# Layer 2's four-head attention: two heads side by side in the array's columns, softmax sums apart

## The chip, the cores and the metric

The kernel runs on one core of one Trainium2 chip. The metric is the device time of one execution in microseconds. "Before" was run three times.

## The reference

The program is a graph network of four layers, each with a graph part and a feed-forward part; it has 3125 nodes of 256 features. The change touches the first attention of layer 2's graph part (four heads of 64 features). For an edge from source s to target d:

```python
h = (x @ W).reshape(n, H, C)                      # H = 4, C = 64
es = jnp.einsum('nhc,hc->nh', h, a_src)[src]
ed = jnp.einsum('nhc,hc->nh', h, a_dst)[dst]
e = jax.nn.leaky_relu(es + ed, negative_slope=0.2)
m = jax.ops.segment_max(e, dst, num_segments=n)
p = jnp.exp(e - m[dst])
z = jax.ops.segment_sum(p, dst, num_segments=n)
alpha = p / z[dst]
out = jax.ops.segment_sum(h[src] * alpha[:, :, None], dst, num_segments=n)
```

## The kernel before

The kernel handles the graph densely. A table in HBM holds, for each pair of source and target node, how often the edge occurs (`counts`). Nodes are padded to 25 tiles of 128. `attend_heads` computes scores for source tile by target tiles as full blocks, takes their exponential and multiplies by the counts, so that absent edges vanish; a product with the features then sums over sources.

`gat` (line 1778) calls `attend_heads` (line 1303) twice in the program: for layer 0's feed-forward part (`l0f_gat`, four heads of 4 features, so a width of 5 with the column of ones; this is the branch called `slim`) and for layer 2 (`l2g_a`, four heads of 64 features, width 65, the other branch). The diff leaves what `slim` does as it was.

The work is cut in rounds, spans, batches and units. A round is a pair of heads (`per = 2`), and there are two. A span is up to four target tiles, 512 columns: seven spans a round, the last of them with one tile (128 columns). In the text spans are counted 0 to 13; 6 and 13 are those of one tile. A batch is one of the 25 source tiles of a span for both heads; a unit is one head of a batch. So the stage has 350 batches and 700 units.

For each unit, in this order:

- TensorE: a score product in bf16 with 6 rows into one of five PSUM buffers `z` (line 1430, at row position 32h), and after ScalarE's bend a second one with 9 rows that adds the rest (line 1439, at row position 64 + 32h).
- ScalarE: `Relu` with a scale on `z` (line 1487), and later `Exp` from `z` into a ring `p` of 12 SBUF buffers (line 1498; the ring lies in the space `all_x`).
- VectorE: the exponential, limited to 1, times the counts (line 1547).
- TensorE: the sum product (line 1450), fp32, 128 sources by the head's 64 features and a column of ones, times `p`. It accumulates over the 25 batches of the span in `acc`, one PSUM bank for each head. Row 64 of it is the softmax sum. In the trace each fp32 product is two records (two passes).

TensorE's queue runs a loop over batches b: score products of b, second score products of b-1, sum products of b-4 (`lag = 4`). At the first batch of a new span the sum product waits until ScalarE has copied that head's accumulator away (`flatten`, line 1475). TensorE then transposes the copy (`turn_back`, line 1415), once for each head, at the 4th and the 7th batch of the next span; the second of these waits until VectorE has used the first. VectorE adds a small number to the sums, takes the reciprocal and multiplies (`finish`, lines 1528, 1531, 1535), in three parts after set units (16 to 18 and 22 to 24 of the span).

VectorE has one more task in the stage, the "looks" (line 1516): a maximum over a row of 3200 sources, one for each target tile and head, by which the scores of the coming span are shifted. There are 100; 12 of them are done ahead of the stage, and 88 are spread over the units. GpSimd turns their results into columns (`cols`) that TensorE transposes (line 1406) and ScalarE copies (line 1466) before the span begins.

SyncE loads counts and mask rows ahead of their use. The order on each engine is written out by hand, with semaphores between the engines.

## Time and profile before

| | |
|---|---|
| median of three runs | 5538.3 us (5535.16 to 5543.15) |
| the profiled execution | 5540.65 us |
| its span | 5538.5 us |
| TensorE busy | 4345.2 us (78%) |
| VectorE busy | 3239.0 us (58%) |
| ScalarE busy | 2114.2 us (38%) |
| GpSimd busy | 1233.8 us (22%) |
| sum products of the stage (line 1450) | 644.6 us busy |
| VectorE's products of the stage (line 1547) | 405.0 us busy |
| exponentials and bends of the stage (1498, 1487) | 353.7 and 344.3 us busy |

The share over the whole span says little about one stage, as the stages have different limits. The stage of the change lies from 3035 to 3862 us. In the rows below, PE is TensorE's matmuls, PEld its weight loads, DVE VectorE, ACT ScalarE, POOL GpSimd, SPq the queue of SyncE. A merged line of the timeline such as "1.93 PE ... x4" is four instructions that follow or overlap each other in 1.93 us. The arrow in brackets names what ended the idle time before the instruction. "PEclk" is the granted clock of TensorE as a share of its full speed.

### The profile page before, as it was taken

What the parts mean: (1) busy time and instruction counts of PE and PEld (TensorE: products, weight loads), DVE (VectorE), ACT (ScalarE), POOL (GpSimd) and SP (SyncE); (2) the same over time, 40 slices, a digit from 0 to 9 for tenths busy, and PEclk for the clock granted to TensorE, in tenths of its full rate; (3) what the DMA queues carried; (4) which work ended last, traced back from release to release, by engine and by line L of the source; (5) the groups of instructions that cost most, each with busy time, mean ns of one, the idle gap of its engine ahead of it and who ended that gap; (6) DMA issues with size and microseconds to landing.
All of it is one profiled execution on the core that took longest, in us unless ns stands there. A gap on an engine that the chain in (4) does not pass through costs nothing. (4 is left out here: it accounts for less than half of the span.)

```text
span 5538.5 us, 59101 instructions
## 1 busy us (share of the span) xinstructions
PE 4345.2 (78%) x18690; PEld 2859.3 (52%) x18690; DVE 3239.0 (58%) x6093; ACT 2114.2 (38%) x4158; POOL 1233.8 (22%) x1488
## 2 busy tenths in 40 slices
PE   1447559976874989799997998999697596989677
PEld 1335447763114767677774223223576464757466
DVE  7867461126977479621115998995797245453533
ACT  0003232125881055422223887888455111021322
POOL 1577777700300010000000112110011210000055
PEclk9968789996877999889998998999899698999889
DMA  8205441144535655400002443443453334644077
GB/s 347 121 1 177 138 146 49 39 142 161 167 107 180 211 187 190 115 1 0 0 0 87 152 160 126 160 160 95 158 192 113 122 111 138 200 145 152 24 211 216
DMA packets 453232, 720.19 MB, mean 130 GB/s; under 512 B 113846, under 2 KB 255538, under 8 KB 446940
## 3 DMA queue, kind: packets, MB, share of 16 engines
q1 hardware_dynamic: 402124, 674.29, 36.6%
q0 software_dynamic: 31152, 22.08, 1.6%
q10 hardware_dynamic: 19680, 20.48, 1.2%
q8 instruction: 132, 2.16, 0.2%
q14 instruction: 144, 1.18, 0.1%
HBM read 587.11 MB, written 134.25 MB: 130 GB/s over the span
## 5 line engine op out<-in xcount | busy, mean ns | idle before, releaser
L1450 PE MATMUL l2g_a_agg_acc<-all_x,l2g_a_h 128*65 128x512 f32 (+1 forms) x1400 | 644.6, 585 | 23.8 <-ACT l2g_a_agg_flat L1475 21.1
L428 POOL DMA_INDIRECT table<-first_count,first_cell x416 | 451.6, 1085 | 283.8 <-DVE first_cell L376 148.8
L1547 DVE SCALAR_TENSOR_TENSOR all_x<-all_x,l2g_a_agg_counts 128x512 f32<-128x512 f32 (+1 forms) x700 | 405.0, 627 | 121.5 <-ACT all_x L1498 121.2
L1487 ACT ACTIVATE l2g_a_agg_z<-l2g_a_agg_z 128x512 f32<-128x512 f32 (+1 forms) x700 | 344.3, 538 | 141.2 <-PE l2g_a_agg_z L1430 115.9
L2030 DVE SCALAR_TENSOR_TENSOR all_x<-l1f_moe_py,l1f_gate,all_x 128x256 f32 x200 | 96.7, 484 | 439.8 <-PE l1f_moe_py L1987 439.8
L1498 ACT ACTIVATE all_x<-l2g_a_agg_z 128x512 f32<-128x512 f32 (+1 forms) x700 | 353.7, 569 | 0.1
L883 PE MATMUL l3g_agg_acc<-l3g_agg_halves,l3g_agg_exact 128*128 128x512 f32 x1250 | 304.2, 398 | 51.7 <-DVE l3g_agg_exact L936 46.7
L1450 PEld LDWEIGHTS l2g_a_agg_acc<-all_x,l2g_a_h 128*65 128x65 f32 x1400 | 169.6, 144 | 284.9 <-issue 205.2
L2014 ACT ACTIVATE l1f_moe_hid<-l1f_moe_ph,l1f_vec 128x640 f32<-128x640 f32 x160 | 141.3, 883 | 417.2 <-PE l1f_moe_ph L2001 417.2
L1681 PE MATMUL l1g_gat_agg_acc<-l1g_gat_h,l1g_gat_agg_p 128*128 128x257 f32 x1250 | 282.3, 386 | 21.1 <-DVE l1g_gat_agg_p L1768 14.2
L1681 PE MATMUL l2g_b_agg_acc<-l2g_b_h,l2g_b_agg_p 128*128 128x257 f32 x1250 | 283.4, 387 | 19.6 <-DVE l2g_b_agg_p L1768 12.8
L883 PEld LDWEIGHTS l3g_agg_acc<-l3g_agg_halves,l3g_agg_exact 128*128 128x128 f32 x1250 | 237.4, 191 | 114.2 <-DVE l3g_agg_exact L936 47.9
L428 POOL DMA_INDIRECT table<-all_count,all_cell x256 | 255.4, 998 | 86.8 <-issue 83.7
L1681 PEld LDWEIGHTS l2g_b_agg_acc<-l2g_b_h,l2g_b_agg_p 128*128 128x128 f32 x1250 | 237.9, 193 | 62.6 <-DVE l2g_b_agg_p L1768 20.1
L1681 PEld LDWEIGHTS l1g_gat_agg_acc<-l1g_gat_h,l1g_gat_agg_p 128*128 128x128 f32 x1250 | 236.7, 192 | 63.9 <-DVE l1g_gat_agg_p L1768 21.9
L2110 DVE TENSOR_TENSOR l0f_moe_part<-l0f_moe_py,l0fw_b 128x256 f32<-128x256 f32 x100 | 42.5, 425 | 305.8 <-PE l0f_moe_py L2087 305.8
L936 DVE TENSOR_SCALAR l3g_agg_exact<-l3g_agg_counts 128x640 fp32r<-128x640 f32 x250 | 123.3, 493 | 147.4 <-PE l3g_agg_acc L883 141.7
L1043 PE MATMUL l0g_agg_acc<-l0g_agg_halves,l0g_agg_exact 128*128 128x512 f32 x575 | 141.5, 402 | 70.6 <-DVE first_z L1081 70.5
L1016 ACT ACTIVATE l0g_agg_mask<-l0g_agg_pt,first_unit 128x512 bf16<-128x512 f32 (+3 forms) x175 | 101.6, 637 | 242.4 <-PE l0g_agg_pt L1065 236.0
L1547 DVE SCALAR_TENSOR_TENSOR l0f_gat_agg_p<-l0f_gat_agg_p,l0f_gat_agg_counts 128x512 f32<-128x512 f32 x256 | 163.1, 685 | 43.7 <-ACT l0f_gat_agg_p L1498 43.7
L2001 PE MATMUL l1f_moe_ph<-l1f_xt,l1f_w 128*128 x640 | 184.3, 442 | 0.0
L1987 PE MATMUL l1f_moe_py<-l1f_w,l1f_moe_hid 128*128 128x256 f32 x800 | 179.7, 380 | 5.3 <-ACT l1f_moe_hid L2014 5.3
(804 smaller groups left out, 9110.2 us busy)
## 6 DMA issues: line engine op xcount, KB each, us to landing
l3g_agg_counts<-table SPq DMA_DIRECT2D x250, 320.0 KB, 3.5
l2g_a_agg_counts<-table SPq DMA_DIRECT2D x300, 256.0 KB, 4.4
table<-counting_eye_rows SPq DMA_DIRECT2D x25, 1600.0 KB, 37.3
l0g_agg_counts<-table SPq DMA_DIRECT2D x125, 320.0 KB
l1g_agg_counts<-table SPq DMA_DIRECT2D x125, 320.0 KB, 3.4
l2g_a_mask<-far SPq DMA_DIRECT2D x50, 800.0 KB, 4.4
l1g_gat_agg_counts<-table SPq DMA_DIRECT2D x150, 256.0 KB, 3.8
l2g_b_agg_counts<-table SPq DMA_DIRECT2D x150, 256.0 KB, 4.0
```

The source lines that it names most:

```text
L428: pool.indirect_dma_start(self.table, bass.IndirectOffsetOnAxis(ap=self.cell[:, b, p:p + 1], axis=0), self.count(b, p), None, bounds_check ...
L883: last = pe.matmul(acc[:, to % n_banks, :], exact[:, i % n_exact, j * P:(j + 1) * P], halves[:, k, :], start=(k == 0), stop=False, skip_gr ...
L936: dve.tensor_scalar(exact[:, i % n_exact, :], counts[:, i % n_ring, :], WHOLE, None, ALU.min).then_inc(counts_set, 1)
L1043: last = pe.matmul(acc[:, j, :], exact[:, i % n_exact, j * P:(j + 1) * P], halves[:, k, :], start=(kk == 0), stop=end, skip_group_check=True)
L1450: pe.matmul(to, rhs(t, r * per + h), p[:, u % n_p, 0:n], start=(t == 0), stop=(t == nt - 1), skip_group_check=True).then_inc(summed, 1)
L1487: act.activation(z[:, u % nz, 0:n], z[:, u % nz, 0:n], ACT.Relu, scale=1.0 - SLOPE).then_inc(bent, 1)
L1498: act.activation(p[:, u % n_p, 0:n], z[:, u % nz, 0:n], ACT.Exp).then_inc(exp_ready, 1)
L1547: dve.scalar_tensor_tensor(out=w, in0=w, scalar=1.0, in1=counts[:, b % n_counts, 0:n], op0=ALU.min, op1=ALU.mult).then_inc(weighted, 1)
L1681: last = pe.matmul(acc[:, j, 0:width], p[:, u % n_p, j * P:(j + 1) * P], rhs(t, 0), start=(t == 0), stop=(t == nt - 1), skip_group_check=True)
L1987: last = pe.matmul(py[:, ny % 4, 0:D], hid[-1][:, e % nh[-1], k, tt * P:(tt + 1) * P], last_w[:, e, k, :], start=(k == 0), stop=(k == k_la ...
L2001: last = pe.matmul(ph[:, nb % 2, j, 0:half], w[:, e, k, m * P:(m + 1) * P], rhs, start=(k == 0), stop=(k == kk - 1))
L2014: act.activation(hid[kind][:, e % nh[kind], m, :].rearrange("p (j n) -> p j n", j=2), ph[:, nb % 2, :, 0:half], func, bias=bias[:, e, m:m ...
```

## The change

The two heads' features go to one PSUM bank: head 0 to partitions 0 to 63, head 1 to partitions 64 to 127, with a product of 64 columns each. The softmax sums are computed apart. A product with the single column of ones goes to partition 0, 32, 64 or 96 of a second bank, and these are issued after every second batch, four in a row (two heads of two batches); at the last batch of a span, two. Batches of even and odd number so accumulate in separate rows, and a matrix `picks` of ones and zeros adds them when they are turned back. `flatten` copies 128 rows of both banks, and the first sum product of a span waits for both copies. `turn_back` is done for two target tiles at a time, each with a full transpose and a product with `picks`; `finish` handles two tiles and both heads.

```diff
+    def totals_at(b):
+        sp, t = divmod(b, nb)
+        return sp * -(-nb // 2) + t // 2 + 1
+
+    def tiles_of(sp, k):
+        m = spans[sp][2]
+        return range(2 * k, 2 * k + 2) if 2 * k + 2 <= m else range(m - 1, m)
...
-        flat = s.sb("flat", [64 if slim else width, 1 if slim else per, 512])
+        flat = s.sb("flat", [64 if slim else P, 1 if slim else 2, 512])
+        picks = None if slim else s.sb("picks", [P, per])
...
+                else:
+                    pool.memset(picks[:], 0.0).then_inc(cols_set, 1)
+                pool.wait_ge(cols_set, 3)
                 pool.memset(cols[:, :, 0:2, 0:3], 1.0).then_inc(cols_set, 1)
+                for k in range(0 if slim else 2 * per):
+                    pool.wait_ge(cols_set, 4 + k)
+                    pool.memset(picks[32 * k:32 * k + 1, k % per:k % per + 1], 1.0).then_inc(cols_set, 1)
...
+                        for i, j in enumerate(tiles_of(sp, k)):
+                            pe.transpose(misc[:, i * P:(i + 1) * P], flat[:, 0, j * P:(j + 1) * P], c.ident[:])
+                            last = pe.matmul(misc[:, 2 * P + i * per:2 * P + (i + 1) * per], flat[:, 1, j * P:(j + 1) * P], picks[:],
+                                             start=True, stop=True, skip_group_check=True)
...
+                def add_up(b):
+                    sp, t, r, t0, n = batch(b)
+                    for h in range(per):
+                        u = b * per + h
+                        pe.wait_ge(weighted, u + 1)
+                        if t == 0 and sp:
+                            pe.wait_ge(flat_ready, sp * per)
+                        pe.matmul(acc[f * h:f * (h + 1), 0, 0:n], rhs(t, r * per + h)[:, 0:f], p[:, u % n_p, 0:n], start=(t == 0),
+                                  stop=(t == nt - 1), skip_group_check=True).then_inc(summed, 1)
+                    if t % 2 == 0 and t < nt - 1:
+                        return
+                    for back in range(t % 2, -1, -1):
+                        for h in range(per):
+                            at, u = 32 * (per * ((t - back) % 2) + h), (b - back) * per + h
+                            last = pe.matmul(acc[at:at + 1, 1, 0:n], rhs(t - back, r * per + h)[:, f:f + 1], p[:, u % n_p, 0:n],
+                                             start=(t - back < 2), stop=(t - back >= nt - 2), skip_group_check=True)
+                    last.then_inc(totalled, 1)
+
+                if whole:
+                    pe.matmul(acc[:, 1, :], c.zero[0:1, 0:P], c.zero[0:1, 0:512], start=True, stop=True, skip_group_check=True)
...
+                        act.wait_ge(summed, (sp + 1) * nb * per)
+                        act.wait_ge(totalled, (sp + 1) * -(-nb // 2))
                     if sp:
+                        act.wait_ge(back_ready, sp * backs)
+                    rows = slice(32 * h, 32 * h + width) if slim else slice(0, P)
...
                                 act.wait_ge(summed, u - n_p + 1)
+                                if whole:
+                                    act.wait_ge(totalled, totals_at((u - n_p) // per))
...
+                        first, m = t0 + tiles_of(sp, k)[0], len(tiles_of(sp, k))
+                        sums = misc[:, 0:m * P].rearrange("p (j h w) -> p h j w", j=m, w=f)
+                        totals = misc[:, 2 * P:2 * P + m * per].rearrange("p (j h) -> p h j", h=per)
```

## Rows read from the trace of the kernel before

**Rows 1.** Busy time by stretch: whole stage, spans 1 to 3, 7 to 10, 4, 12.

```profile
core 0: us, PE busy (x) PEld busy (x) DVE busy (x) ACT busy (x) POOL busy (x), PEclk, DMA share, GB/s
3046.90:3858.40 811.50, 752.03 (x2929) 222.10 (x2930) 704.66 (x954) 670.59 (x1434) 125.38 (x195) 0.94 0.43 141
3106.40:3295.60 189.20, 176.24 (x637) 47.69 (x636) 176.25 (x217) 158.58 (x310) 28.82 (x45) 0.95 0.46 156
3462.50:3713.30 250.80, 234.28 (x850) 64.12 (x848) 234.46 (x289) 212.50 (x417) 39.55 (x60) 0.95 0.46 158
3295.60:3357.20 61.60, 57.14 (x212) 15.70 (x212) 49.38 (x68) 52.23 (x103) 6.22 (x15) 0.97 0.45 149
3776.10:3831.70 55.60, 52.92 (x201) 14.35 (x200) 36.41 (x59) 49.56 (x102) 6.47 (x15) 1.00 0.32 91
```

**Rows 2.** Timeline of TensorE, one batch of span 4's kind (start us, us, engine, line).

```profile
3335.48 0.39 PE L1430 MATMUL l2g_a_agg_z<-l2g_a_agg_top_rows,l2g_a_src_rows 6*128 6x512 bf16 x2
3335.49 0.39 PE L1439 MATMUL l2g_a_agg_z<-l2g_a_agg_top_rows,l2g_a_src_rows 9*128 9x512 bf16 x2
3335.81 1.93 PE L1450 MATMUL l2g_a_agg_acc<-all_x,l2g_a_h 128*65 128x512 f32 x4
3337.67 0.39 PE L1430 MATMUL l2g_a_agg_z<-l2g_a_agg_top_rows,l2g_a_src_rows 6*128 6x512 bf16 x2
```

**Rows 3.** Timelines of ScalarE and VectorE without looks; last, layer 0's VectorE.

```profile
3335.90 1.07 ACT L1487 ACTIVATE l2g_a_agg_z<-l2g_a_agg_z 128x512 f32<-128x512 f32 x2
3336.87 1.09 ACT L1498 ACTIVATE all_x<-l2g_a_agg_z 128x512 f32<-128x512 f32 x2
...
3337.51 1.29 DVE L1547 SCALAR_TENSOR_TENSOR all_x<-all_x,l2g_a_agg_counts 128x512 f32<-128x512 f32 x2 [0.90 <-ACT all_x L1498]
...
1592.85 1.29 DVE L1547 SCALAR_TENSOR_TENSOR l0f_gat_agg_p<-l0f_gat_agg_p,l0f_gat_agg_counts 128x512 f32<-128x512 f32 x2 [0.68 <-ACT l0f_gat_agg_p L1498]
```

**Rows 4.** Timeline of VectorE in span 0, with looks.

```profile
3097.61 3.69 DVE L1547 SCALAR_TENSOR_TENSOR all_x<-all_x,l2g_a_agg_counts 128x512 f32<-128x512 f32 x6
3101.23 3.48 DVE L1516 CUSTOM_DVE_ANT_0 l2g_a_junk<-l2g_a_es_own,l2g_a_mask 128x3200 bf16<-128x3200 f32 x1
```

**Rows 5.** Timeline of TensorE in layer 0's attention (`slim` branch).

```profile
1500.99 1.03 PE L1450 MATMUL l0f_gat_agg_acc<-l0f_gat_agg_p,l0f_gat_h 128*5 128x512 f32 x4
1501.95 0.38 PE L1430 MATMUL l0f_gat_agg_z<-l0f_gat_agg_top_rows,l0f_gat_src_rows 6*128 6x512 bf16 x1
```

**Rows 6.** Timeline of VectorE in span 1: idle at its start and after the chain.

```profile
3116.33 1.29 DVE L1547 SCALAR_TENSOR_TENSOR all_x<-all_x,l2g_a_agg_counts 128x512 f32<-128x512 f32 x2 [1.58 <-ACT all_x L1498]
...
3143.27 0.73 DVE L1547 SCALAR_TENSOR_TENSOR all_x<-all_x,l2g_a_agg_counts 128x512 f32<-128x512 f32 x1 [0.89 <-ACT all_x L1498]
```

**Rows 7.** Busy time by stretch: layer 0's spans 1 to 5.

```profile
1385.90:1577.80 191.90, 159.58 (x677) 25.24 (x673) 187.30 (x263) 166.52 (x334) 51.64 (x75) 0.82 0.50 165
```

**Rows 8.** Timelines of TensorE and VectorE at the start and seventh batch of span 1.

```profile
3110.79 3.58 PE L1450 MATMUL l2g_a_agg_acc<-all_x,l2g_a_h 128*65 128x512 f32 x4 [1.73 <-ACT l2g_a_agg_flat L1475]
...
3130.48 0.43 PE L1415 MATMUL l2g_a_agg_misc<-all_ident,l2g_a_agg_flat 65*128 65x65 f32 x4 [2.73 <-DVE l2g_agg L1535]
...
3129.91 0.42 DVE L1535 TENSOR_TENSOR l2g_agg<-l2g_a_agg_misc,l2g_a_agg_total 128x256 f32<-128x256 f32 x1
...
3132.88 1.29 DVE L1547 SCALAR_TENSOR_TENSOR all_x<-all_x,l2g_a_agg_counts 128x512 f32<-128x512 f32 x2 [1.95 <-ACT all_x L1498]
```

**Rows 9.** By line: `finish`'s product; transposes of 128 and, in the timeline, of 65 columns.

```profile
L1535 DVE TENSOR_TENSOR l2g_agg<-l2g_a_agg_misc,l2g_a_agg_total x28: 216/417/423, 3129.9 to 3861.4; 128x256 f32<-128x256 f32 x24, 128x64 f32<-128x64 f32 x4
...
L1406 PE MATMUL l2g_a_agg_misc<-all_ident,l2g_a_agg_cols x50: 272/273/477, 3040.4 to 3821.9; 128*128 128x128 f32 x50
...
3120.77 0.41 PE L1415 MATMUL l2g_a_agg_misc<-all_ident,l2g_a_agg_flat 65*128 65x65 f32 x4
```

**Rows 10.** Timelines of GpSimd and VectorE at the stage's start.

```profile
3035.97 0.12 POOL L1370 MEMSET l2g_a_agg_cols<- 128x24 f32 x1
...
3046.89 1.29 DVE L1547 SCALAR_TENSOR_TENSOR all_x<-all_x,l2g_a_agg_counts 128x512 f32<-128x512 f32 x2 [14.70 <-ACT all_x L1498]
```

More of the change, by code:

```diff
@@ L1316, in attend_heads @@
     f = width - 1
-    w_back = 64 if slim else width
+    whole = not slim
+    halves = 2
     def batch(b):
@@ L1413, in turn_back @@
                         pe.wait_ge(back_read, sp * backs + k)
-                    for j in range(spans[sp][2]):
-                        last = pe.transpose(misc[:, j * w_back:(j + 1) * w_back], flat[0:w_back, k, j * P:(j + 1) * P],
-                                            c.ident[0:w_back, 0:w_back])
-                    last.then_inc(back_ready, 1)
+                    if slim:
+                        for j in range(spans[sp][2]):
+                            last = pe.transpose(misc[:, j * 64:(j + 1) * 64], flat[0:64, 0, j * P:(j + 1) * P], c.ident[0:64, 0:64])
+                    else:
+                        for i, j in enumerate(tiles_of(sp, k)):
+                            pe.transpose(misc[:, i * P:(i + 1) * P], flat[:, 0, j * P:(j + 1) * P], c.ident[:])
+                            last = pe.matmul(misc[:, 2 * P + i * per:2 * P + (i + 1) * per], flat[:, 1, j * P:(j + 1) * P], picks[:],
+                                             start=True, stop=True, skip_group_check=True)
+                    last.then_inc(back_ready, 1)
+                def add_up(b):
[17 more added lines that the diff above has]
+                    pe.matmul(acc[:, 1, :], c.zero[0:1, 0:P], c.zero[0:1, 0:512], start=True, stop=True, skip_group_check=True)
                 turn_tops(0)
@@ L1443, in _ @@
                         sp, t, r, t0, n = batch(b - lag)
-                        for h in range(per):
+                        if whole:
+                            add_up(b - lag)
+                        for h in range(per if slim else 0):
                             u = (b - lag) * per + h
@@ L1470, in flatten @@
                     n = spans[sp][2] * P
[L1471 removed]
+                    if slim:
+                        act.wait_ge(summed, (sp + 1) * nb * per - (per - 1 - h))
+                    else:
+                        act.wait_ge(summed, (sp + 1) * nb * per)
+                        act.wait_ge(totalled, (sp + 1) * -(-nb // 2))
                     if sp:
[L1473 to L1474 removed]
+                        act.wait_ge(back_ready, sp * backs)
+                    rows = slice(32 * h, 32 * h + width) if slim else slice(0, P)
                     act.activation(flat[rows, 0 if slim else h, 0:n], acc[rows, h, 0:n], ACT.Copy).then_inc(flat_ready, 1)
@@ L1520, in finish @@
                     r, t0, m = spans[sp]
-                    nh = per if slim else 1
                     done = 2 * (sp * backs + k)
-                    pitch = 32 if slim else width
-                    sums = misc[:, 0:m * nh * pitch].rearrange("p (j h w) -> p h j w", j=m, w=pitch)
-                    tot = total[:, 0:nh, 0:m]
+                    first = t0
+                    if slim:
+                        sums = misc[:, 0:m * per * 32].rearrange("p (j h w) -> p h j w", j=m, w=32)
+                        totals = sums[:, :, :, f]
+                    else:
+                        first, m = t0 + tiles_of(sp, k)[0], len(tiles_of(sp, k))
+                        sums = misc[:, 0:m * P].rearrange("p (j h w) -> p h j w", j=m, w=f)
+                        totals = misc[:, 2 * P:2 * P + m * per].rearrange("p (j h) -> p h j", h=per)
+                    tot = total[:, :, 0:m]
                     if part == 0:
                         dve.wait_ge(back_ready, sp * backs + k + 1)
-                        dve.tensor_scalar(tot, sums[:, :, :, f], eps, None, ALU.add).then_inc(fin, 1)
+                        dve.tensor_scalar(tot, totals, eps, None, ALU.add).then_inc(fin, 1)
                     elif part == 1:
@@ L1533, in finish @@
                         dve.wait_ge(fin, done + 2)
-                        for h in range(nh):
-                            last = dve.tensor_tensor(out(t0, m, r * per + k + h), sums[:, h, :, 0:f],
+                        for h in range(per):
+                            last = dve.tensor_tensor(out(first, m, r * per + h), sums[:, h, :, 0:f],
                                                      over_last(total[:, h, 0:m], f), ALU.mult)
```

17 lines of the change are left out of this document (7 added, 10 removed).

## The prediction

> **What bounds the kernel now.** I read the page's totals first, then a table of the attention stage cut at its spans, then short timelines inside it. The profiled execution took 5540.65 us, of which the span is 5538.5 and 2.15 lie around it; the median of the three runs is 5538.3. Terms below are differences inside the span and are taken off the median, which the profiled execution misses by 0.04%.
>
> The changed branch runs in one stage, from 3035 to 3862 us, some 15% of the time. It has 14 spans of 25 batches (two rounds of six spans with four target tiles and one with a single tile). The cut by spans is the view that matters [rows 1]: its second and third rows are the seven full spans in which eight "looks" (the mask reductions) stand, spans 1 to 3 and 7 to 10. In their 440.0 us VectorE is busy for 410.7, TensorE for 410.5 and ScalarE for 371.1. So nothing there is far from being the bound. The spans with fewer looks are different: in span 4 VectorE is busy for 49.4 of 61.6 us, in span 12 for 36.4 of 55.6, while TensorE stays at 57.1 and 52.9.
>
> The steady rhythm shows which engine paces. With no look in the way a batch (two heads) takes 2.19 us on TensorE: four score products that run side by side, 0.32 us from their start to the first sum product, then four passes of the two fp32 products in 1.87 us, one after another [rows 2]. ScalarE has four activations in such a batch, which it starts 0.49 us apart (two take 1.07 to 1.09 us with their overlap), so 1.94 us of work. VectorE needs 1.29 and waits 0.90 for ScalarE, which was fed late by TensorE [rows 3]. Where looks are spread in, VectorE repeats six products and one look: 3.69 + 3.48 with overlaps is 7.03 us for three batches, 2.34 each [rows 4]. So the stage has two regimes: with looks VectorE's 2.34 is the bound and TensorE's 2.19 is just under it; without looks TensorE's 2.19 is.
>
> **The change part by part.**
>
> *Two heads in the columns.* The stage has 700 products of 65 columns in two passes each (1400 records). With 64 columns from partition 0 and 64 from partition 64 the two heads can run at once. The rows that tell are those of layer 0's attention, whose branch already puts its two heads at partitions 0 and 32: its four passes take 1.03 us against 1.93, and the next score product starts 0.96 us after the first sum product rather than 1.87 [rows 5]. Bounds: 0.96 a batch if 64-wide halves behave as those, 1.87 if they don't. I take 0.96, the row nearest in kind; only the width differs.
>
> *Totals as one-column products.* 700 more products, issued by fours after every second batch, at partitions 0, 32, 64, 96 (the last batch of a span by two). No row shows four column tiles at once. Side by side they cost what a pair does, 0.96 us a group; two at a time 1.87; all in turn 3.7 (eight passes of 0.455). I take 0.96, since the four score products, at four different row positions, do run four at once [rows 2]. TensorE's batch is then 0.32 + 0.96 = 1.28 or, with totals, 2.24: 1.76 on average, below ScalarE's 1.94. The odd batch of 2.24 overruns ScalarE by 0.3, but three of the four score buffers it needs were issued ahead and the even one is short, so I leave 0.03 a batch: 1.97, which is also the rhythm that layer 0's stage shows without looks (VectorE waits 0.68 instead of 0.90) [rows 3].
>
> One rule speaks against this. The Trainium skill, "TensorEngine Tiling (Array Packing)", Key Properties, says that changing the tiling mode drains the array, and the change adds one more mode between the halves and the quarters. The trace agrees, with a small price: two passes in turn take 0.96 us to the next score product and four take 1.87, so a pass is 0.455 and 0.05 is left for the change of mode, which my 0.96 holds already [rows 2, 5]. The same page's section PSUM Bottleneck says that tiling speeds the array and not what empties its results; by it the gain would be that of ScalarE and VectorE alone, which is what the sum below comes to from rows.
>
> What this is worth, regime by regime. Without looks 2.19 falls to 1.97: -0.22 a batch. VectorE's waits of 0.9 us, one a batch, number 11 in span 4, 8 in span 5, 11 in span 11 and 17 in span 12, in all 47: -10.3 us [rows 3]. With looks the batch stays at VectorE's 2.34. There only VectorE's idle time can go: in the seven full-look spans 440.0 us less 410.7 busy is 29.3, or 4.2 a span. Of it 1.95 is one fixed chain (next paragraph); 2.25 are a stall of 0.9 to 1.6 at the span's start (1.58 in span 1) and one or two of 0.5 and 0.9 after the chain, where VectorE had used up what was ready [rows 6]. A faster TensorE lets ScalarE run ahead and cover these: in layer 0's spans 1 to 5 VectorE is busy for 187.3 of 191.9 us, 97.6%, although that stage has the same start of a span [rows 7]. -2.1 for each of seven spans is -14.7, -1.3 in span 0 and -1.2 at the start of span 11: -17.2.
>
> *The start of a span.* The first sum product now waits for both flattening copies of ScalarE where head 0 waited for the first. TensorE stands 1.73 us before it today [rows 8]; it will stand about 1.06 longer (an exponential and the second copy) and then do in 0.96 what took 1.87, while head 1 had to wait for the second copy anyway. The end of it is the same: 0. Bounds: -0.1 to +1.0 a span. The copies are of 128 rows instead of 65; the time goes by the 512 elements: 0. The new waits of the exponential on the totals name products that stand ahead of its own score product in TensorE's queue, so they are met already: 0.
>
> *Turning back.* At the seventh batch of a span TensorE waits for VectorE to have used the first half: 2.73 us, and then VectorE waits 1.95 for new exponentials; this chain is in every span but the first [rows 8]. It starts at a fixed unit of VectorE, so a faster TensorE gains nothing in it. It gets longer: two 128-wide transposes (0.27 each) and two tiny products with 128-column weights replace four 65-wide ones (0.41 for four), which I put at +0.2, between 0 and +0.5. VectorE finishes with two products of 128 elements instead of one of 256 (0.42; 64 elements take 0.22, so about 0.29 each), +0.16 twice a span [rows 9]. Per span +0.2 and +0.3, in 13 spans +6.5.
>
> *Start and end of the stage.* GpSimd clears `picks` and writes four ones in a row, each waiting for the last, ahead of the chain that feeds the first scores. VectorE idles 14.7 us until that chain is through [rows 10]. Five memsets of 0.12 with some 0.08 between them: +1.0. The end has both turns in a row: +0.3. The single-tile spans (6 and 13) are a chain of waits between small instructions; fewer passes on the one side, more instructions on the other: 0, within -4 to +4.
>
> *The clock.* The granted clock is 0.95 to 0.97 in the full spans and falls to the lower of its two levels (1.2 GHz) after the stalls of 1.73 and 2.73 us; four passes then take 3.58 us [rows 8]. In layer 0's stage, where TensorE is busy for 83%, it is 0.82 [rows 7]. TensorE will idle more here too: in each 7.03 us with a look it will have 5.3 us of work, so about 1.7 us of idle time in one piece. I expect 0.88 to 0.93 granted. At the lower level a batch costs 3.5 us; but such a stretch follows a look, when up to three batches of exponentials lie ready for VectorE (TensorE's sum product trails its score product by four batches), 3.7 us of its work. So I charge +3 for the stage.
>
> The sum: -10.3 - 17.2 + 6.5 + 1.3 + 3 = -16.7, about -17, which gives 5521 us, 0.3% less.
>
> **The rivals.**
>
> A, as above, 5521; its own range 5511 to 5530.
>
> B, slower, by the clock. If more than half of the 88 looks drop the clock and the reserve of exponentials is not there, each costs the difference between 3.5 and 2.34, 1.2 us: 50 times is +60; with it the gain at the spans' starts is lost, the gain without looks stays at -10, and the fixed costs are 8: +58, 5596. It decides from some 17 looks on (17 times 1.2 is the 20 that A gains ahead of its own charge for the clock). For it: layer 0's 0.82, and that each low stretch doubles a fuller batch. Against it: layer 0's VectorE was busy 97.6% under just that clock.
>
> C, four quarters run two at a time. TensorE's batch is 0.32 + 0.96 + 0.94 = 2.22 on average, about what it was: nothing gained without looks, starts of spans as now, fixed costs +8: 5546. If all four go in turn (0.32 + 0.96 + 1.85 = 3.1 us a batch) all 300 full batches are bound by TensorE and cost +0.8 each: about 5780.
>
> D, ScalarE and VectorE hold it all. The stalls at a span's start stay, since they come from ScalarE's copies, not from TensorE: -10.3 + 7.8 + 2, about 5538. For it: ScalarE's two copies and one exponential are 1.6 us at each start whatever TensorE does. Against it: layer 0's 97.6%.
>
> E, the gain is larger: the clock costs VectorE nothing (-3), turning back hides behind the look that is due then (-6.5), and the single-tile spans take their lower bound (-4): -30, 5508.
>
> F, the change doesn't do what it says: 64-wide halves run one after the other. A batch is 0.32 + 1.87 + 0.48 = 2.67 us; +0.33 on some 250 batches with looks, +0.48 on 47 without, +8: about +113, 5651.
>
> **How the numbers follow.** A 0.5; D 0.18; E 0.12; B 0.08; C 0.07 (all but 0.02 of it by twos); F 0.05. Less than 0.2% (11 us) can't be told from no change by this measurement. Faster by more: A but for 0.06 of it, all of E and a little of D, 0.62. Within: two thirds of D, the edge of A, most of C: 0.23. Slower: B, F, the rest of C: 0.15. The range must hold A, E and D: 5503 to 5545.
>
> **What would show it.** Right: the sum products of a batch in about 1.0 us, groups of totals in about 1.0; VectorE's waits of 0.90 down to 0.68 in spans 4, 5, 11, 12; full-look spans of about 61.5 us with VectorE idle only near unit 20; span 12 near 52; ScalarE busy above 0.9 of it. Wrong: totals of 1.9 us or more; a granted clock under 0.85 with VectorE idle after looks (B); stalls at unit 8 unchanged (D). If TensorE's busy time in the stage is not well below the present 752 us, the halves did not overlap.

## The result: slower by 1.0%

The changed kernel takes 5595.7 us in the median (5592.6 to 5600.6) against 5540.7 for the kernel before on the same chip, a ratio of 1.010 (95% interval 1.008 to 1.012). The forecast was 5521, range 5503 to 5545. The loss lies in the one stage. First the page of the changed kernel: its span and its costliest lines of that stage (x count | busy us, mean ns | idle us before, releaser). The sum products are line 1448 now, the totals 1455, the first score products 1472 and the second 1481, the bend 1535, the flattening copy 1523, the exponential 1548, VectorE's product 1602. The last fence has VectorE's product on the page of before.

```profile
span 5590.8 us, 62050 instructions
L1602 DVE SCALAR_TENSOR_TENSOR all_x<-all_x,l2g_a_agg_counts 128x512 f32<-128x512 f32 (+1 forms) x700 | 406.5, 627 | 170.9 <-ACT all_x L1548 170.7
L1535 ACT ACTIVATE l2g_a_agg_z<-l2g_a_agg_z 128x512 f32<-128x512 f32 (+1 forms) x700 | 349.9, 551 | 203.5 <-PE l2g_a_agg_z L1472 202.5
L1448 PE MATMUL l2g_a_agg_acc<-all_x,l2g_a_h 128*64 128x512 f32 (+1 forms) x1400 | 396.5, 634 | 34.7 <-ACT l2g_a_agg_flat L1523 30.8
...
L1455 PE MATMUL l2g_a_agg_acc<-all_x,l2g_a_h 128*1 128x512 f32 (+1 forms) x1400 | 192.6, 607 | 0.0
```

```profile
L1547 DVE SCALAR_TENSOR_TENSOR all_x<-all_x,l2g_a_agg_counts 128x512 f32<-128x512 f32 (+1 forms) x700 | 405.0, 627 | 121.5 <-ACT all_x L1498 121.2
```

The sum products fell from 644.6 us busy to 396.5, and 192.6 of totals came. VectorE's work is the same (406.5 against 405.0), but it idles 170.9 us ahead of it, where the page of before has 121.5. ScalarE waits 202.5 us for score products, where it waited 115.9.

The same table as in [rows 1], of the changed kernel: the whole stage, spans 1 to 3, 7 to 10, 4, 12, and span 13; and below it span 13 of the kernel before, which no row above shows.

```profile
3042.30:3906.70 864.40, 746.66 (x4365) 176.31 (x4362) 708.56 (x980) 660.95 (x1434) 98.95 (x195) 0.88 0.40 133
3100.50:3300.10 199.60, 171.23 (x952) 37.53 (x948) 177.09 (x223) 156.06 (x310) 20.16 (x45) 0.92 0.44 148
3477.80:3744.10 266.30, 229.54 (x1269) 50.10 (x1270) 236.07 (x297) 209.00 (x416) 25.79 (x60) 0.91 0.45 149
3300.10:3367.40 67.30, 57.96 (x320) 12.49 (x316) 49.75 (x69) 51.83 (x103) 5.54 (x15) 0.90 0.42 138
3811.20:3872.20 61.00, 53.59 (x305) 11.37 (x297) 36.77 (x62) 48.63 (x101) 5.51 (x15) 0.92 0.29 82
3872.20:3906.70 34.50, 31.85 (x304) 13.80 (x302) 13.28 (x58) 19.48 (x96) 0.00 (x0) 0.61 0.11 32
```

```profile
3831.70:3858.40 26.70, 24.52 (x205) 14.51 (x204) 13.29 (x56) 19.43 (x98) 0.00 (x0) 1.00 0.14 41
```

The stage went from 811.5 to 864.4 us, and the span as a whole grew by 52.3: what lies ahead of the stage and behind it differs by -4.6 and +4.0 us. The seven full-look spans take 465.9 us where they took 440.0 [rows 1], with 413.2 of VectorE's work instead of 410.7. Spans 4, 5, 11 and 12 together grew by 18.7, span 13 by 7.8. TensorE's busy time hardly fell (752.0 to 746.7), although it has less to do, because the granted clock fell from 0.94 to 0.88. By these shares some 200 us of the stage are at the lower level, against some 100 before.

The steady part did what was hoped on TensorE and not on ScalarE. The timeline of TensorE in span 4 of the changed kernel, two batches:

```profile
3354.84 0.39 PE L1472 MATMUL l2g_a_agg_z<-l2g_a_agg_top_rows,l2g_a_src_rows 6*128 6x512 bf16 x2
...
3355.16 1.08 PE L1448 MATMUL l2g_a_agg_acc<-all_x,l2g_a_h 128*64 128x512 f32 x4
3356.17 0.39 PE L1472 MATMUL l2g_a_agg_z<-l2g_a_agg_top_rows,l2g_a_src_rows 6*128 6x512 bf16 x1
3356.89 0.38 PE L1472 MATMUL l2g_a_agg_z<-l2g_a_agg_top_rows,l2g_a_src_rows 6*128 6x512 bf16 x1 [0.33 <-ACT all_x L1548]
...
3357.21 1.08 PE L1448 MATMUL l2g_a_agg_acc<-all_x,l2g_a_h 128*64 128x512 f32 x4
3358.22 1.04 PE L1455 MATMUL l2g_a_agg_acc<-all_x,l2g_a_h 128*1 128x512 f32 x8
3359.19 0.39 PE L1472 MATMUL l2g_a_agg_z<-l2g_a_agg_top_rows,l2g_a_src_rows 6*128 6x512 bf16 x2
```

Two 64-column products, four passes, take 1.08 us, and the next instruction starts 1.01 after they began. Four one-column products, eight passes, take 1.04 (0.97 to the next). So both kinds of column tiles (products in different columns of the array) run at once. But the batch without totals takes 2.05 us (3354.84 to 3356.89), because the score product of head 1 must wait 0.33 us for an exponential to free its buffer, and the batch with totals takes 2.30. Together 4.35 us for two, 2.175 a batch, where it was 2.19 [rows 2].

The start of a span and the seventh batch are where the time went. Timeline of TensorE, span 2 of the changed kernel (1436 and 1437 are the turning back), then of VectorE:

```profile
3173.01 2.10 PE L1448 MATMUL l2g_a_agg_acc<-all_x,l2g_a_h 128*64 128x512 f32 x4 [2.73 <-ACT l2g_a_agg_flat L1523]
...
3175.58 1.98 PE L1448 MATMUL l2g_a_agg_acc<-all_x,l2g_a_h 128*64 128x512 f32 x4
3177.48 1.88 PE L1455 MATMUL l2g_a_agg_acc<-all_x,l2g_a_h 128*1 128x512 f32 x8
...
3193.73 0.45 PE L1436 MATMUL l2g_a_agg_misc<-all_ident,l2g_a_agg_flat 128*128 128x128 f32 x1 [3.46 <-DVE l2g_agg L1590]
...
3194.86 0.60 PE L1472 MATMUL l2g_a_agg_z<-l2g_a_agg_top_rows,l2g_a_src_rows 6*128 6x512 bf16 x2
...
3195.40 1.97 PE L1448 MATMUL l2g_a_agg_acc<-all_x,l2g_a_h 128*64 128x512 f32 x4
3197.30 1.88 PE L1455 MATMUL l2g_a_agg_acc<-all_x,l2g_a_h 128*1 128x512 f32 x8
```

```profile
3177.29 1.29 DVE L1602 SCALAR_TENSOR_TENSOR all_x<-all_x,l2g_a_agg_counts 128x512 f32<-128x512 f32 x2 [2.29 <-ACT all_x L1548]
...
3186.53 1.29 DVE L1602 SCALAR_TENSOR_TENSOR all_x<-all_x,l2g_a_agg_counts 128x512 f32<-128x512 f32 x2 [1.75 <-ACT all_x L1548]
...
3193.10 0.48 DVE L1590 TENSOR_TENSOR l2g_agg<-l2g_a_agg_misc,l2g_a_agg_total 128x128 f32<-128x128 f32 x2
...
3197.11 1.29 DVE L1602 SCALAR_TENSOR_TENSOR all_x<-all_x,l2g_a_agg_counts 128x512 f32<-128x512 f32 x2 [2.93 <-ACT all_x L1548]
```

At the start TensorE stands 2.73 us for the second copy (1.73 before, [rows 8]). The clock then falls, and the first two batches and their totals take 2.10, 1.98 and 1.88 us, twice their time. In span 1 of the kernel before it falls at this place too (3.58 us for four passes, [rows 8]), but is back at its upper level for the second batch, and falls again behind the turning back of the seventh:

```profile
3114.62 1.93 PE L1450 MATMUL l2g_a_agg_acc<-all_x,l2g_a_h 128*65 128x512 f32 x4
...
3131.17 3.53 PE L1450 MATMUL l2g_a_agg_acc<-all_x,l2g_a_h 128*65 128x512 f32 x4
```

At the seventh batch TensorE stands 3.46 us (2.73 before), and now the turning back itself and the scores behind it run at the lower clock: 1.13 us from 3193.73 to the score product, where the four products took 0.43 at the upper level [rows 8] and the score product came 0.36 after the first. VectorE idles 2.29, 1.75 and 2.93 us at units 8, 14 and 20; in span 1 of the kernel before it was 1.58, nothing and 1.95 [rows 6, 8].

### The profile page after: what moved, and what is told of

Same layout as the page of the kernel before. It is cut to its first block and busy times, and to the rows that moved or that the text cites. A ratio compares the mean times of both kernels' runs of the same rounds, so it can differ in the third digit from the quotient of the medians.

```text
span 5590.8 us, 62050 instructions
## 1 busy us (share of the span) xinstructions
PE 4337.4 (78%) x20147; PEld 2812.8 (50%) x20147; DVE 3242.3 (58%) x6121; ACT 2104.0 (38%) x4158; POOL 1206.3 (22%) x1493
## 5 line engine op out<-in xcount | busy, mean ns | idle before, releaser
L1602 DVE SCALAR_TENSOR_TENSOR all_x<-all_x,l2g_a_agg_counts 128x512 f32<-128x512 f32 (+1 forms) x700 | 406.5, 627 | 170.9 <-ACT all_x L1548 170.7
L1535 ACT ACTIVATE l2g_a_agg_z<-l2g_a_agg_z 128x512 f32<-128x512 f32 (+1 forms) x700 | 349.9, 551 | 203.5 <-PE l2g_a_agg_z L1472 202.5
L1448 PE MATMUL l2g_a_agg_acc<-all_x,l2g_a_h 128*64 128x512 f32 (+1 forms) x1400 | 396.5, 634 | 34.7 <-ACT l2g_a_agg_flat L1523 30.8
L1472 PE MATMUL l2g_a_agg_z<-l2g_a_agg_top_rows,l2g_a_src_rows 6*128 6x512 bf16 (+1 forms) x700 | 188.4, 395 | 43.6 <-ACT all_x L1548 42.5
L1472 PEld LDWEIGHTS l2g_a_agg_z<-l2g_a_agg_top_rows,l2g_a_src_rows 6*128 6x128 bf16 x700 | 45.9, 92 | 345.9 <-ACT all_x L1548 191.4
L1455 PE MATMUL l2g_a_agg_acc<-all_x,l2g_a_h 128*1 128x512 f32 (+1 forms) x1400 | 192.6, 607 | 0.0
```

Of the source, the lines that this page charges most:

```text
L1448: pe.matmul(acc[f * h:f * (h + 1), 0, 0:n], rhs(t, r * per + h)[:, 0:f], p[:, u % n_p, 0:n], start=(t == 0), stop=(t == nt - 1), skip_grou ...
L1455: last = pe.matmul(acc[at:at + 1, 1, 0:n], rhs(t - back, r * per + h)[:, f:f + 1], p[:, u % n_p, 0:n], start=(t - back < 2), stop=(t - bac ...
L1472: pe.matmul(z[:, u % nz, 0:n], src_rows[at:at + 6, r, t * P:(t + 1) * P], top_rows[at:at + 6, sp % 2, 0:n], start=True, stop=False, skip_g ...
L1535: act.activation(z[:, u % nz, 0:n], z[:, u % nz, 0:n], ACT.Relu, scale=1.0 - SLOPE).then_inc(bent, 1)
L1602: dve.scalar_tensor_tensor(out=w, in0=w, scalar=1.0, in1=counts[:, b % n_counts, 0:n], op0=ALU.min, op1=ALU.mult).then_inc(weighted, 1)
```

## The experiments

Each ran beside the kernel before on the same chip. "Difference" is the median less that of the kernel before, measured beside it; the changed kernel has +55.0. The stage is the stretch of its profile from VectorE's first to its last product. The profiled executions of e5, e7, e8 and e12 took 5 to 13 us more than their medians, most of it outside the stage. e1 and e8 leave most of the softmax sums out.

| label | edit | median us | difference | ratio (95%) | stage us |
|---|---|---|---|---|---|
| before | | 5540.7 | 0 | | 811.5 |
| changed | | 5595.7 | +55.0 | 1.010 (1.008 to 1.012) | 864.4 |
| e1_no_totals | no groups of totals | 5534.9 | -1.3 | 1.000 (0.999 to 1.001) | 802.8 |
| e2_split_flat | sums wait for their own bank | 5571.4 | +35.2 | 1.006 (1.005 to 1.008) | 841.6 |
| e3_before_both_flats | before, waits for both copies | 5563.9 | +27.7 | 1.005 (1.004 to 1.007) | 836.4 |
| e4_early_scores | scores ahead of totals | 5612.0 | +75.8 | 1.013 (1.011 to 1.015) | 881.0 |
| e5_late_back | second turning back later | 5539.2 | +0.9 | 1.001 (1.000 to 1.002) | 806.6 |
| e6_before_late_back | before, the same | 5510.0 | -28.3 | 0.994 (0.993 to 0.996) | 781.3 |
| e7_split_late | e2 and e5 | 5514.9 | -23.5 | 0.996 (0.995 to 0.997) | 784.2 |
| e8_no_totals_split_late | e1, e2 and e5 | 5483.7 | -54.6 | 0.990 (0.988 to 0.991) | 753.8 |
| e9_warm_chain | 14 one-row products of zeros | 5592.2 | +50.3 | 1.010 (1.008 to 1.011) | 862.5 |
| e10_pairs | totals by twos each batch | 5620.5 | +78.7 | 1.015 (1.013 to 1.017) | 884.3 |
| e11_warm_full | 3 full products of zeros | 5564.5 | +25.8 | 1.006 (1.004 to 1.007) | 832.8 |
| e12_even_backs | e2, turning back after even batches | 5507.7 | -31.0 | 0.994 (0.993 to 0.996) | 778.9 |

### The totals

```diff
-                    if t % 2 == 0 and t < nt - 1:
+                    if t < nt - 1:
                         return
```

> The changed kernel with the groups of one-column products left out but for the last batch of each span, and 1.0 added to the sums (so the softmax sums are not computed; everything else is as changed). Theory T, the groups are the bulk of the loss (0.97 us on TensorE after every second batch, twice that at the lower clock right after a span's start): batches without looks at 1.97 us, the 1.8 us idle of VectorE at unit 14 gone, full-look spans near 62 us instead of 66.5, the whole about 5535 (5522 to 5545). Theory W, the waits for both copies and the longer turning back are the bulk: only the rhythm without looks improves, about 5583 (5575 to 5590).

Theory T's number came: 5534.9, 56 us below the changed kernel by the differences, and VectorE's idle time of 1.75 us at unit 14 is gone from most spans. Busy time by stretch, the stage and span 4, then VectorE's timeline in span 4 without looks:

```profile
3042.80:3845.60 802.80, 660.71 (x3034) 171.55 (x3036) 704.93 (x980) 656.02 (x1434) 134.61 (x195) 0.84 0.44 143
3288.90:3348.60 59.70, 49.33 (x221) 11.97 (x220) 49.30 (x70) 50.48 (x102) 6.66 (x15) 0.83 0.47 155
```

```profile
3334.31 1.29 DVE L1602 SCALAR_TENSOR_TENSOR all_x<-all_x,l2g_a_agg_counts 128x512 f32<-128x512 f32 x2 [0.68 <-ACT all_x L1548]
```

Without totals the batch is 1.97 us, with the wait of 0.68 that layer 0's stage shows [rows 3]. So the halves alone give the forecast rhythm there, and the totals take it back. But even without them the stage is only 9 us below that of the kernel before, and the clock is lower still (0.84). The idle time at unit 20 stays at 2.9 us in full spans.

### The wait for both copies

```diff
                         if t == 0 and sp:
-                            pe.wait_ge(flat_ready, sp * per)
+                            pe.wait_ge(flat_ready, (sp - 1) * per + 1)
...
+                    if t == 1 and sp:
+                        pe.wait_ge(flat_ready, sp * per)
                     for back in range(t % 2, -1, -1):
```

> The changed kernel, but the first sum products of a span wait for the copy of their own bank alone, and the first group of totals for both. Theory W: TensorE's stall at a span's start falls from 2.7 to 1.7 us, in 13 spans -12 us, and up to -25 where the lower clock then lasts one piece less: 5570 to 5584. Theory T: the start is set by ScalarE's order and by the groups, and the totals of the second batch wait instead: 5590 to 5597.

The sums of both heads go to the first bank, so they need only its copy. -19.8 us against the changed kernel, inside theory W's range (5571.4). So both theories hold in part. For the other side, the same wait was put into the kernel before:

```diff
-                                pe.wait_ge(flat_ready, (sp - 1) * per + h + 1)
+                                pe.wait_ge(flat_ready, (sp - 1) * per + h + 1 if slim else sp * per)
```

> The kernel before, but the first sum product of a span waits for both copies, as in the changed one. The prediction priced this wait at 0 in the changed kernel, since both heads then run at once; here head 0's product (0.94 us) is no longer hidden behind the second copy. If the wait costs what it uncovers: +0.9 to +1.9 in each of 13 spans, of which VectorE's reserve may swallow part: 5548 to 5565. If the reserve swallows it all: 5538 to 5543.

+27.7 us. TensorE's timeline at the start of span 2, and busy time of span 13:

```profile
3167.81 3.42 PE L1450 MATMUL l2g_a_agg_acc<-all_x,l2g_a_h 128*65 128x512 f32 x4 [2.70 <-ACT l2g_a_agg_flat L1475]
```

```profile
3841.50:3876.40 34.90, 32.77 (x202) 20.03 (x201) 13.31 (x56) 19.47 (x97) 0.00 (x0) 0.63 0.11 31
```

One microsecond more of waiting (2.70 for 1.73) costs about 17 us over the rest of the stage. A further 8 are span 13, where the granted clock is 0.63 instead of 1.00, and its 25 short batches take 34.9 us instead of 26.7. Span 13 of the changed kernel is the same case (0.61, 34.5 us); so is that of e6_before_late_back (0.62, 34.5 us), which does not have this wait, so these 8 us can't be put down to it.

### The uneven batches

In this kernel the first score products of a batch are a function `score`, called at its old place unless they are issued already:

```diff
                     if t % 2 == 0 and t < nt - 1:
                         return
+                    score(b + lag + 1)
                     for back in range(t % 2, -1, -1):
```

> The changed kernel, but the first score products of the next batch are issued ahead of each group of totals rather than behind it. If the uneven batches (2.30 with a group, 2.05 without, held back by the five score buffers) are why the rhythm did not fall to 1.97: about 2.0 us a batch without looks, 47 batches by 0.17 is -8 us, with some more in the other spans 5575 to 5587. If not the order but the total of TensorE's work counts, or one more change of mode eats it: 5592 to 5600.

The rival won, and by more than it said: +20.8 us on the changed kernel. Timelines of TensorE and ScalarE in it:

```profile
3370.95 1.04 PE L1456 MATMUL l2g_a_agg_acc<-all_x,l2g_a_h 128*1 128x512 f32 x8
3371.92 0.39 PE L1489 MATMUL l2g_a_agg_z<-l2g_a_agg_top_rows,l2g_a_src_rows 9*128 9x512 bf16 x2
...
3373.25 0.39 PE L1476 MATMUL l2g_a_agg_z<-l2g_a_agg_top_rows,l2g_a_src_rows 6*128 6x512 bf16 x2
...
3375.62 1.04 PE L1456 MATMUL l2g_a_agg_acc<-all_x,l2g_a_h 128*1 128x512 f32 x8
3376.59 0.39 PE L1489 MATMUL l2g_a_agg_z<-l2g_a_agg_top_rows,l2g_a_src_rows 9*128 9x512 bf16 x2
```

```profile
3372.34 1.08 ACT L1556 ACTIVATE all_x<-l2g_a_agg_z 128x512 f32<-128x512 f32 x2 [0.30 <-PE l2g_a_agg_z L1489]
3373.67 1.07 ACT L1543 ACTIVATE l2g_a_agg_z<-l2g_a_agg_z 128x512 f32<-128x512 f32 x2 [0.24 <-PE l2g_a_agg_z L1476]
```

Two batches take 4.67 us (3371.92 to 3376.59), since the score products that ran four at once are now two and two, and ScalarE waits twice (0.30 and 0.24) instead of once. The other way to even the batches (the waits that count the groups are changed with it):

```diff
-                    if t % 2 == 0 and t < nt - 1:
-                        return
-                    for back in range(t % 2, -1, -1):
+                    for back in (0,):
```

> The changed kernel with the totals issued after every batch, two at a time (two column tiles), instead of four after every second batch. If four at once cost what two cost, this doubles their time on TensorE: every batch 2.25 to 2.3 us against 2.30 and 2.05 now, +0.1 in the 47 batches without looks (+5), and more at the starts of spans at the lower clock: 5605 to 5635. If the evenness were worth more than the doubled work: below 5595.

+23.7 us on the changed kernel, inside the expected range. Timeline of TensorE:

```profile
3350.94 1.08 PE L1448 MATMUL l2g_a_agg_acc<-all_x,l2g_a_h 128*64 128x512 f32 x4
3351.95 1.03 PE L1453 MATMUL l2g_a_agg_acc<-all_x,l2g_a_h 128*1 128x512 f32 x4
3352.91 0.39 PE L1470 MATMUL l2g_a_agg_z<-l2g_a_agg_top_rows,l2g_a_src_rows 6*128 6x512 bf16 x2
...
3353.24 1.08 PE L1448 MATMUL l2g_a_agg_acc<-all_x,l2g_a_h 128*64 128x512 f32 x4
```

A pair of totals takes 1.03 us and starts the next work after 0.96, as a group of four does. Every batch is 2.3 us.

### The second turning back

```diff
-                        if sp >= 1 and t in range(3, 3 + 3 * backs, 3):
-                            turn_back(sp - 1, t // 3 - 1)
+                        if sp >= 1 and t in ((3,) if slim else (3, 9)):
+                            turn_back(sp - 1, t // 9)
...
-                        if at >= 0 and at // 6 < backs and at % 6 < 3:
-                            finish(sp - 1, at // 6, at % 6)
+                        if at >= 0 and at // 12 < backs and at % 12 < 3:
+                            finish(sp - 1, at // 12, at % 12)
```

> The changed kernel, but the second turning back of a span stands three batches later in TensorE's queue (after the 10th batch) and VectorE's finish of it six units later, so that TensorE need not wait for VectorE's first finish. The chain at unit 20 (VectorE idle 2.2 to 2.9 us in 13 spans) should go, and with it the second stretch at the lower clock: -2.8 x 13 is -36, 5556 (5550 to 5568). Rival: VectorE's idle time moves to another unit, since TensorE's work holds it; then 5580 to 5595.

> The kernel before with the same shift of the second turning back. VectorE's idle 1.9 us at unit 20 should go in 13 spans, and some of the 0.5 and 0.9 at units 26 and 28: -25 to -35, about 5508. Rival: in full-look spans TensorE's 2.19 a batch takes the place at once, half the gain: 5520 to 5530.

The changed kernel gains 54.1 us by it, half as much again as was expected, and the kernel before 28.3, as expected. Spans 1 to 3 of the kernel before with the edit:

```profile
3107.20:3282.30 175.10, 169.16 (x641) 45.97 (x640) 175.10 (x217) 158.69 (x310) 32.04 (x45) 1.00 0.50 169
```

VectorE is busy for 175.1 of 175.1 us, at a granted clock of 1.00, where it was 176.25 of 189.2 [rows 1]. So TensorE's 2.19 a batch never was a limit in these spans. It was the chain through the turning back, and what the clock did after it. VectorE's stalls at the starts of these spans went with it. At the start of span 1 TensorE still stands 1.73 us, but the four passes that took 3.58 us [rows 8] now take 2.01:

```profile
3111.55 2.01 PE L1450 MATMUL l2g_a_agg_acc<-all_x,l2g_a_h 128*65 128x512 f32 x4 [1.73 <-ACT l2g_a_agg_flat L1475]
```

So the length of the stall alone does not decide whether the clock falls. Ten full spans follow a full one, and each starts with this stall of 1.73 us: the four passes take more than 2.01 us in seven of them in the kernel before, and in four here.

> The changed kernel with both edits, the sum products' wait for their own bank alone and the later second turning back. If the two stalls are independent: 5571 - 36 = 5535 (5528 to 5545), as fast as the kernel before, and slower than the kernel before with the later turning back by what the groups of totals cost. If they are not: above 5545.

> The same two edits with the groups of totals left out but for the last batch of each span, and 1.0 added to the sums. It shows what two heads in the columns would be worth without the totals and without the two stalls: batches without looks 1.97, full-look spans at VectorE's 59 to 60 us. About 5492 (5480 to 5505). If ScalarE or the start of the span holds it: above 5510.

Both edits give 5514.9, better than the expected 5535, and -23.5 against +55.0 is the sum of the two (-54.1 and -19.8) within 5 us: the two edits add up. Without totals 5483.7: what four-at-once totals cost with the stalls away is 31 us, where it was 56 with the stalls in place (e1). Span 12 of that last kernel shows what the halves are worth where no look stands:

```profile
3730.90:3779.90 49.00, 42.63 (x213) 10.49 (x212) 36.37 (x61) 47.96 (x101) 6.66 (x15) 0.97 0.36 103
```

49.0 us instead of 55.6 [rows 1].

### The clock

```diff
+                        if whole and sp >= 1 and t == 6 and n == 512:
+                            for _ in range(14):
+                                pe.matmul(acc[:, 1, :], c.zero[0:1, 0:P], c.zero[0:1, 0:512], start=False, stop=False, skip_group_check=True)
```

> The changed kernel with 14 products of zeros (bf16, one row, some 0.21 us each, added to the totals' bank, so the values stay) ahead of the second turning back, in TensorE's stall of 3.5 us before it. They do nothing but keep the array at work. Theory K, the chain at unit 20 grew from 1.9 to 2.9 us because the clock now falls before it and not after: the granted clock stays at its upper level there, VectorE's idle time at unit 20 is 2.2 to 2.4 and the two stretches of 3.4 us at the lower clock after it go; -0.6 to -2 in 11 spans, 5570 to 5588. Rival, the new form of turning back and finishing is what grew: unit 20 stays at 2.8 or more and the time at 5592 or above.

Inconclusive: the clock fell in spite of the products. In the next one they are of the array's full size (`blank` is 128 by 128 zeros):

```diff
+                            for _ in range(3):
+                                pe.matmul(acc[:, 1, :], blank[:], flat[:, 0, :], start=False, stop=False, skip_group_check=True)
```

> As the kernel with products of zeros ahead of the second turning back, but three fp32 products of 128 rows by 128 columns of zeros times the flattened sums (0.9 us each at the upper level), since the 14 one-row products ran for 3.2 us and the clock fell all the same. Theory K (the clock falls before the chain, and that is its growth): now the clock holds, unit 20 at 2.2 to 2.4 us, the turning back in 0.7 us rather than 1.1, 5570 to 5588. Rival (the new form of turning back): unit 20 stays at 2.8 or more with the clock at its upper level, 5592 or above. If the clock falls even so, the question stays open.

Timelines of TensorE in the first and in the second, and of VectorE in the second:

```profile
3322.78 3.19 PE L1498 MATMUL l2g_a_agg_acc<-all_zero 1*128 1x512 bf16 x14
3326.30 0.45 PE L1436 MATMUL l2g_a_agg_misc<-all_ident,l2g_a_agg_flat 128*128 128x128 f32 x1 [0.34 <-DVE l2g_agg L1593]
...
3327.98 1.97 PE L1448 MATMUL l2g_a_agg_acc<-all_x,l2g_a_h 128*64 128x512 f32 x4
```

```profile
3312.43 2.84 PE L1500 MATMUL l2g_a_agg_acc<-l2g_a_agg_flat,l2g_a_agg_blank 128*128 128x512 f32 x6
3315.96 0.30 PE L1438 MATMUL l2g_a_agg_misc<-all_ident,l2g_a_agg_flat 128*128 128x128 f32 x1 [0.69 <-DVE l2g_agg L1595]
...
3316.59 0.39 PE L1474 MATMUL l2g_a_agg_z<-l2g_a_agg_top_rows,l2g_a_src_rows 6*128 6x512 bf16 x2
...
3316.92 1.08 PE L1450 MATMUL l2g_a_agg_acc<-all_x,l2g_a_h 128*64 128x512 f32 x4
```

```profile
3318.63 1.29 DVE L1607 SCALAR_TENSOR_TENSOR all_x<-all_x,l2g_a_agg_counts 128x512 f32<-128x512 f32 x2 [2.21 <-ACT all_x L1553]
```

After one-row products of 3.19 us the four passes of the sums take 1.97 us, the lower level; after full ones of 2.84 us they take 1.08, the upper. The turning back then takes 0.63 us instead of 1.13, and unit 20 idles 2.2 us instead of 2.9 (in spans 5 and 12 the products of zeros are themselves in the way, and it idles 2.9). The kernel is 29 us faster while doing 2.8 us more useless work in each of 11 spans. This confirms theory K: the clock falls ahead of the turning back, and holding it gives 29 us. Not all of the 29 are of that place, since the clock holds at more of the spans' starts too: behind the same stall of 2.73 us the first sums take 1.17 us in six of ten full spans, where the changed kernel has two. And the 29 us are not a share of the 55. The kernel before also loses the clock at its seventh batch, only behind the turning back (3.53 us for four passes in span 1), and no run here holds it there.

### A version that beats both

This kernel has the sums wait for their own bank alone, as e2, and its turnings back are moved to the 5th and the 11th batch, where no group of totals stands:

```diff
+                        if sp >= 1 and t in ((3,) if slim else (4, 10)):
+                            turn_back(sp - 1, t // 10)
...
+                        at = i - per * (lag + 4 + whole)
```

> The changed kernel with the wait for its own bank alone, and both turnings back after batches that carry no group of totals (the 5th and the 11th), VectorE's finishes two and eight units later. In the kernel with the late second turning back VectorE still idles 1.8 us at unit 14 in every other span, where a group and a turning back fall together. If that is the cause: -1.6 in 6 to 8 spans against the 5515 there, about 5504 (5498 to 5511). If it is the stall at the span's start arriving late: no change, 5511 to 5518.

5507.7, 31.0 below the kernel before. By these differences it is 7.5 better than e7, but the intervals overlap. The traces show the effect more plainly: of the full-look spans, 2, 8 and 10 have some 1.7 us of idle time of VectorE at unit 14 in e7, and here spans 1 and 10 have 0.9 and the largest of the others is 0.5. So the place of the turning back explains part of that idle time. It is the fastest complete kernel here, but the kernel before with the late turning back alone (5510.0, -28.3) can't be told from it.

## Why the prediction was wrong

The forecast was 17 us less, and 55 more were measured. Two steps that it priced at little carry the loss, and two gains that it counted did not come. The differences in the table show the two costly steps. Moving the second turning back takes 54.1 us off the changed kernel and 28.3 off the kernel before, so the change made that chain some 26 us dearer. Removing the wait for both copies after that (e5 to e7) takes off 24. What is left is 5 us between e7 and e6, which these runs can't tell from nothing. Together they are the 55. The forecast had +0.5 a span, +6.5 in all, for the first, and 0 for the second.

*Right:* two heads at once (1.01 us forecast 0.96), four totals at once (0.97 forecast 0.96), the start of the stage (VectorE idles 15.3 us instead of 14.7), the turning back's own growth (0.36 to 0.63 us at the upper clock, forecast +0.2), VectorE's finish (0.42 to 0.48, forecast +0.16 and measured +0.06), and that VectorE's work would hardly change.

*Wrong, the batch without looks.* The step was "I leave 0.03 a batch: 1.97". It is 2.175. I took the mean of TensorE's two kinds of batch (1.76) as the pace, though a batch of 2.24 holds ScalarE up and the next of 1.28 does not make it good: there TensorE stands 0.33 us until an exponential frees a score buffer. That more score buffers would cure this was not tried. At the measured rhythm the term of -10.3 is about -0.7; 1.97 came only without totals. And since the starts and the seventh batches of these spans got longer, spans 4, 5, 11 and 12 grew by 18.7 us in all.

*Wrong, "the end of it is the same: 0".* This was the wait for both copies. The stall itself was priced rightly (2.73 for 1.73, with 1.01 of sums behind it for 1.87), and at the upper level of the clock the arithmetic holds. It left the clock out. In span 2 of the changed kernel the lower level lies over two batches, so that 1.01 becomes 2.10, and over the group of totals of the second, 1.88 instead of 0.97, which the kernel before does not have. From the beginning of the stall to the end of that group it is 9.1 us (3170.28 to 3179.36), where span 1 of the kernel before needs 7.5 for the stall and two batches (3109.06 to 3116.55), though its clock falls too. Removing the wait gave 19.8 us, or 24.4 with the other stall away; adding it to the kernel before cost 27.7, of which 8 are span 13. The bound of +1.0 a span (13) was too low.

*Wrong, "a faster TensorE gains nothing in it", and the chain's +0.2 and +0.3.* It does not gain, it loses. TensorE arrives earlier (its sums take 1.01 us for 1.87), stands 3.46 us instead of 2.73, and in span 2 and others like it the clock falls before the turning back and not behind it. The chain is in ScalarE's and VectorE's path, so VectorE's idle time at unit 20 went from 1.95 us to 2.9 in six of the eleven full spans that have the chain, and to 2.2 to 2.8 in the others. The turning back's own growth of 0.27 us is the small part of that.

*Wrong, the stalls after the start of a span (-17.2).* They were to be covered by TensorE's lead. In the changed kernel they grew (2.3 at unit 8, 1.8 at unit 14). Layer 0's 97.6%, the evidence for the gain, was of a branch that has no totals. In the seven full-look spans they vanish, but for 0.9 us in one, where both stalls are removed and no totals stand (e8).

*Wrong, the clock's +3.* I looked for it after looks, where VectorE has a reserve, and rival B did too. In the changed kernel it falls twice in a full span, at the start and at the seventh batch, and not at the other looks; both are places where VectorE has nothing ready. Rival B's 5596 is the measured time, but not for its reason: that is luck. The last test of the prediction was misleading as well: TensorE's busy time "not well below 752 us" was to mean that the halves don't overlap. They do; it stayed at 746.7 since some 200 us of the stage were at half the clock (with the stalls shortened or removed it is 709.7 us in e12_even_backs).

The Trainium skill, "TensorE: Matmul & The Clock Gate", Measured speedup vs the span model, has a speedup of 2.38 for three column tiles of 32 at once. The trace is no worse with four: eight fp32 passes in 0.97 us, where eight in turn at 0.455 would be 3.64, a factor of 3.75.

What stays open: why the clock of span 13 falls to some 0.6 in most kernels here and stands at 1.00 in the kernel before, which costs 8 us; and why one stall of a given length drops the clock and another does not. Neither was tried by itself.

## What to carry to other kernels

Where an engine stands for another at a fixed point of each loop, making it faster makes the stall longer; on TensorE the clock can then be at its lower level for what comes next, which is the part that the others wait for. Look first for such a point: moving one group of instructions three batches later gave 28 us to the kernel before with no faster arithmetic. Two heads at once without the totals gave nothing while the stalls stood (e1), and with them out 26 us more than that move alone (e8 against e6). And do not price an uneven loop by its mean: turns of 1.28 and 2.24 us beside an engine that needs 1.94 gave 2.175, not 1.97.

## What the runs showed of the hardware

- Fp32 products in column tiles run at once: two of 64 columns in 1.08 us (four passes), four of one column in 1.04 (eight passes), a pair of one column in 1.03; one after the other four passes of 65 columns take 1.93.
- 14 products of zeros with one row kept TensorE's row of the trace busy for 3.19 us, and the clock fell to 1.2 GHz behind them all the same. Behind three products of zero weights with 128 rows and columns, 2.84 us, it stood at 2.4. So an engine that the profile shows busy can still lose its clock.
- The same stall does not always drop the clock: ahead of the first sums of a span, 1.73 us were followed by four passes of 3.58 us in the kernel before and of 2.01 us in e6_before_late_back.
- TensorE's busy time is no measure of its work when the clock differs: 746.7 us in the stage of the changed kernel and 709.7 in e12_even_backs, for the same products.
